# A fused attention and mixture-of-experts layer on eight cores: the hand-written instruction orders of four engines replaced by new ones

## The chip, the cores and the metric

The kernel runs on all 8 cores of one Trainium2 chip, each with its own 512 tokens and no traffic between cores. The time is the device time of the slowest core, in microseconds (us). The profile is of one execution, read on the slowest core, core 5. Its engines are PE (TensorE, matrix products; PEld is its weight load), DVE (VectorE), ACT (ScalarE), POOL (GpSimd) and SP (SyncE, which here issues DMAs).

## The reference

Tokens of width 256, 4096 in all; per token an attention over its own 16 heads of 16, then a routed feed-forward layer with 16 experts of 176 rows and a shared one of 352, all in f32.

```python
x = x + attn(layernorm(x))            # qkv = x @ W_qkv; per token 16x16 scores between heads, softmax, @ W_out + b_out
t = layernorm(x)
s = sigmoid(t @ gate_w.T)             # 16 experts in 4 groups: best 2 groups, then best 4 experts
comb = normalised weights of the 4 chosen experts, 0 elsewhere
g = silu(t @ W1.T) * (t @ W3.T) * comb    # per expert
x = x + g @ W2 + (silu(t @ Ws1.T) * (t @ Ws3.T)) @ Ws2.T
```

## The kernel before

A core's 512 tokens are 4 tiles of 128. Every engine runs its own program, a straight list of steps written by hand with the tile's or group's number as argument; semaphores join the lists. An engine executes its list strictly in order, so a step that waits holds up all behind it. These lists are what the change replaces; the steps themselves stay as they are.

Matrices are split in two, a rounded high half (fp32r) and the low rest, and a product is three passes of two matmuls (high by high, high by low, low by high). The weights come in 25 loads by SP and are split in 43 pieces of at most 512 columns, in the order of their use. ScalarE writes a piece's high half (`split_piece`, L227); the low half is a subtraction, on GpSimd (L411) or, for the pieces named in `LO_ON_VECTOR`, on VectorE (L465). PE waits through counters (`wait_split`) for all pieces up to the one a product needs: 2 for the first product, 37 for up(5, 0), 41 for up(6, 0).

A tile t goes through these steps, named by the function that issues them:

- first norm: statistics, moments, variance (VectorE), inverse_deviation (GpSimd, L417), normalised (VectorE, L507), n1_transposed (PE, L818), n1_hi (ScalarE), n1_lo (VectorE, L512);
- attention: queries_keys and values (PE, L807), their copies queries_keys_out (ScalarE, L241) and values_out (L249), qk_transposed and v_transposed (VectorE, L530 and L538), dots (PE, L855), v_grouped (PE, L865), maximum, shift, score_transposed (VectorE, L543, L548, L554), softmax_exp (ScalarE, L264), attended (PE, L876), divided (VectorE, three instructions to L567), att_transposed (PE), att_hi, att_lo (L516), projection (PE), residual (VectorE, L573);
- second norm, by the same names with argument 1, n2_transposed, n2_hi, n2_lo (L520);
- the gate: router (PE), router_exp (ScalarE, L278, the function Exp), routing (VectorE, 15 steps, L587 to L623);
- the feed-forward layer in 7 groups of rows, numbered k = 7t to 7t + 6: up(k, 0) and up(k, 1) (PE, into h1 and h3), silu(k) (ScalarE, L285, the function Silu), gated(k) (VectorE, L634 and L637), g_transposed(k) (PE, L924), g_split(k) (ScalarE, L292), g_rest(k) (VectorE, L645), down(k) (PE, L941);
- finish(t) (VectorE, L650) and the store.

ScalarE has a table of functions to load whenever Exp follows Silu or the other way round; its copies need none. A load ahead of silu(k) waits for g_transposed(k − 1); one ahead of an Exp waits for nothing that is late. Each of h1, h3, gps and g is one buffer: up(k, 0) waits for silu(k − 1), up(k, 1) for gated(k − 1), g_transposed(k) for gated(k) and g_rest(k − 1).

Of the kernel before, what the change touches and what calls it, by code (L numbers as in the profile page):

```python
# [96 lines left out]
LO_ON_VECTOR = {1, 3, 11, 13, 22, 35}  # L97


def build(nc, x, weights, b_out, out):  # L100
    with ExitStack() as ctx:
# [119 lines left out]
        def _(act):  # L221
# [76 lines left out]
            split_piece(2, 3, 4, 5)  # L298
            queries_keys_out(0)
            split_piece(6)  # L300
            values_out(0)
            split_piece(7, 8, 9, 10, 11)
            values_grouped(0)
            split_piece(12, 13, 14, 15)
            softmax_exp(0)
            split_piece(16)
            n1_hi(1)
            split_piece(17, 18, 19, 20)
            n1_hi(2)
            split_piece(21)  # L310
            queries_keys_out(1)
            split_piece(22)
            n1_hi(3)
            split_piece(23)
            values_out(1)
            split_piece(24)
            att_hi(0)
            split_piece(25, 26, 27, 28, 29, 30)
            values_grouped(1)
            split_piece(31, 32, 33)  # L320
            softmax_exp(1)
            split_piece(34)
            n2_hi(0)
            split_piece(35)
            queries_keys_out(2)
            split_piece(36)
            values_out(2)
            split_piece(37)
            silu(0)
            router_exp(0)  # L330
            split_piece(38, 39)
            att_hi(1)
            split_piece(40, 41, 42)
            values_grouped(2)
            g_split(0)
            silu(1)
            g_split(1)
            silu(2)
            softmax_exp(2)
            queries_keys_out(3)  # L340
            g_split(2)
            silu(3)
            n2_hi(1)
            g_split(3)
            silu(4)
            router_exp(1)
            g_split(4)
            silu(5)
            silu(6)
            g_split(5)  # L350
            att_hi(2)
            silu(7)
            g_split(6)
            values_out(3)
# [4 lines left out]
            softmax_exp(3)  # L359
            n2_hi(2)  # L360
            g_split(9)
            silu(10)
            router_exp(2)
            g_split(10)
            silu(11)
            values_grouped(3)
            g_split(11)
            silu(12)
            silu(13)
            g_split(12)  # L370
            att_hi(3)
            silu(14)
            g_split(13)
            g_split(14)
            silu(15)
            g_split(15)
            silu(16)
            n2_hi(3)
            g_split(16)
            silu(17)  # L380
            router_exp(3)
# [3 lines left out]
            silu(19)  # L385
            silu(20)
            g_split(19)
            silu(21)
# [16 lines left out]
        def _(pool):  # L405
# [32 lines left out]
            split_piece(0, 2)  # L438
            add_bias(0)
            split_piece(4, 5, 6, 7, 8)  # L440
            inverse_deviation(0, 1)
            split_piece(9, 10)
            inverse_deviation(0, 2)
            add_bias(1)
            split_piece(12)
            inverse_deviation(0, 3)
            add_bias(2)
            split_piece(14)
            add_bias(3)
            split_piece(15, 16, 17, 18, 19, 20, 21)  # L450
# [8 lines left out]
        def _(dve):  # L459
# [200 lines left out]
            split_piece(1)  # L660
            n1_lo(0)
            split_piece(3)
            qk_transposed(0)
            statistics(0, 1)
            v_transposed(0)
            moments(0, 1)
            statistics(0, 2)
            maximum(0)
            variance(0, 1)
            shift(0)  # L670
            moments(0, 2)
            score_transposed(0)
# [3 lines left out]
            moments(0, 3)  # L676
            variance(0, 3)
            split_piece(11)
            n1_lo(1)
            normalised(0, 2)  # L680
            split_piece(13)
            normalised(0, 3)
            n1_lo(2)
            divided(0)
            n1_lo(3)
            qk_transposed(1)
            att_lo(0)
            v_transposed(1)
            maximum(1)
            residual(0)  # L690
            shift(1)
            statistics(1, 0)
            score_transposed(1)
            moments(1, 0)
            variance(1, 0)
            split_piece(22)
            normalised(1, 0)
            n2_lo(0)
            divided(1)
            qk_transposed(2)  # L700
            v_transposed(2)
            routing(0, *range(15))
            att_lo(1)
            gated(0)
            maximum(2)
            residual(1)
            g_rest(0)
            gated(1)
            statistics(1, 1)
            shift(2)  # L710
            moments(1, 1)
            score_transposed(2)
            variance(1, 1)
            g_rest(1)
            split_piece(35)
            gated(2)
            normalised(1, 1)
            qk_transposed(3)
            g_rest(2)
            gated(3)  # L720
            n2_lo(1)
            g_rest(3)
            gated(4)
            routing(1, *range(15))
            g_rest(4)
            gated(5)
            divided(2)
            gated(6)
            g_rest(5)
            att_lo(2)  # L730
            gated(7)
            g_rest(6)
# [3 lines left out]
            variance(1, 2)  # L736
            v_transposed(3)
            finish(0)
            g_rest(7)
            gated(8)  # L740
            normalised(1, 2)
            maximum(3)
            shift(3)
            score_transposed(3)
            g_rest(8)
            gated(9)
            n2_lo(2)
            g_rest(9)
            gated(10)
            routing(2, *range(15))  # L750
            g_rest(10)
            gated(11)
            g_rest(11)
            gated(12)
            divided(3)
            gated(13)
            g_rest(12)
            att_lo(3)
            gated(14)
            g_rest(13)  # L760
            residual(3)
            statistics(1, 3)
            finish(1)
            moments(1, 3)
            variance(1, 3)
            g_rest(14)
            normalised(1, 3)
            gated(15)
            g_rest(15)
            gated(16)  # L770
            n2_lo(3)
            g_rest(16)
            gated(17)
            routing(3, *range(15))
            g_rest(17)
            gated(18)
# [361 lines left out]
```

## Time and profile before

| | |
|---|---|
| time, median of 3 runs | 199.29 us (199.19 to 200.67) |
| the profiled execution | 199.24 us, span of core 5 197.5 us (the cores: 195.3 to 197.5) |
| PE busy | 163.8 us, 83% of the span |
| PEld busy | 140.9 us, 71% |
| VectorE busy | 114.1 us, 58% |
| ScalarE busy | 84.3 us, 43% |
| GpSimd busy | 56.7 us, 29% |
| weight traffic | 11.88 MB in SP's queue, all in the first 42 us |

The shares are means over two unlike stages: an opening of some 60 us, in which weights arrive and are split and attention runs for the first tiles, and a rest in which PE works nearly without a break. The granted clock (PEclk in the profile) is a share of 2.4 GHz: 1.00 is 2.4 GHz and 0.50 is 1.2 GHz.

### The profile page before, as it was taken

The numbers are of one execution on the slowest core, as the hardware profiler recorded it, in microseconds if no ns is written. First come the engines' busy times: TensorE is split into PE (matmuls) and PEld (weight loads), VectorE is DVE, ScalarE is ACT, GpSimd is POOL, SyncE is SP. The second block draws the span as 40 slices with busy tenths as digits, with TensorE's granted clock in tenths as the row PEclk, the third lists the DMA queues.
The fourth block names the chain that finished last, engine by engine and source line by source line (L and its number), as shares of the span: only waits on it lengthen the run. The fifth ranks groups of instructions, "written<-read, shape, count | busy, mean of one in ns | idle before, by whom it ended". The sixth has DMA issues, their size and how long they took to land.

```text
span 197.5 us, 3316 instructions; the slowest of 8 cores (195.3 to 197.5 us)
## 1 busy us (share of the span) xinstructions
PE 163.8 (83%) x1264; PEld 140.9 (71%) x1264; DVE 114.1 (58%) x305; ACT 84.3 (43%) x149; POOL 56.7 (29%) x61
## 2 busy tenths in 40 slices
PE   0264294889929997999999899999997998999982
PEld 0153183768718786999878789988886996888881
DVE  6416986786996894565498274627456423333441
ACT  0628767776934265542225754212255111222210
POOL 6359699929990097000000000001000000000000
PEclk9996558557975999999999999999999999999999
DMA  5999999940000000000000000000000000000000
GB/s 104 188 344 307 278 295 332 328 160 3 0 3 0 0 0 0 3 0 3 2 27 3 0 0 0 3 0 27 3 0 2 2 3 0 27 0 0 3 0 27
DMA packets 4784, 12.22 MB, mean 62 GB/s; under 512 B 640, under 2 KB 1920, under 8 KB 4768
## 3 DMA queue, kind: packets, MB, share of 16 engines
q1 hardware_dynamic: 4720, 11.88, 19.7%
q0 software_dynamic: 48, 0.13, 0.9%
q8 instruction: 10, 0.16, 0.3%
q14 instruction: 6, 0.05, 0.1%
HBM read 11.49 MB, written 0.52 MB: 61 GB/s over the span
## 4 chain that ended last, share of the span: by engine, by line
PE 70%; DVE 9%; ACT 8%; DMA 5%; issue 4%; SPq 2%; ACTq 0%; DVEq 0%
PE h L807 31%; PE y L941 19%; PE gps L924 6%; DMA loaded<-weights 5%; PE scores L807 5%; ACT L285 3%; PE scores L855 3%; PE pa L807 3%; PE ops L876 2%; ACT g L285 2%; SPq L206 2%; DVE work L530 1%; DVE work L548 1%; PE pa L818 1%; ACT w_hi L227 1%
## 5 line engine op out<-in xcount | busy, mean ns | idle before, releaser
L807 PE MATMUL h<-w_hi,xt 128*128 128x512 f32 (+2 forms) x224 | 67.8, 388 | 4.2 <-ACT g L285 4.1
L411 POOL TENSOR_TENSOR w_lo<-loaded,w_hi 128x512 fp32r<-128x512 f32 (+3 forms) x37 | 46.1, 1273 | 6.0 <-ACT w_hi L227 6.0
L807 PEld LDWEIGHTS h<-w_hi,xt 128*128 128x128 f32 x224 | 37.8, 191 | 11.6 <-ACT g L285 5.4
L292 ACT ACTIVATE g_hi<-gps 128x512 fp32r<-128x512 f32 (+2 forms) x28 | 15.4, 551 | 64.9 <-PE gps L924 64.9
L645 DVE TENSOR_TENSOR g_lo<-gps,g_hi 128x512 fp32r<-128x512 f32 (+2 forms) x28 | 17.7, 632 | 32.1 <-ACT g_hi L292 32.1
L807 PE MATMUL h<-w_lo,xt 128*128 128x512 f32 (+2 forms) x112 | 32.6, 372 | 0.0
L637 DVE SCALAR_TENSOR_TENSOR g<-g,comb,h 128x176 f32<-128x176 f32 (+6 forms) x88 | 25.1, 342 | 12.8 <-ACT g L285 9.2
L941 PE MATMUL y<-w_hi,g_hi 128*128 128x256 f32 (+1 forms) x100 | 28.7, 287 | 1.5 <-DVE g_lo L645 1.4
L941 PE MATMUL y<-w_lo,g_hi 128*128 128x256 f32 (+1 forms) x100 | 28.1, 281 | 0.0
L941 PE MATMUL y<-w_hi,g_lo 128*128 128x256 f32 (+1 forms) x100 | 28.1, 281 | 0.0
L227 ACT ACTIVATE w_hi<-loaded 128x512 fp32r<-128x512 f32 (+3 forms) x43 | 24.2, 606 | 6.1 <-DMA loaded<-weights 5.9
L417 POOL TENSOR_TENSOR rstd<-var,neg_half 128x1 f32<-128x1 f32 x8 | 4.8, 604 | 72.4 <-DVE var L500 72.4
L285 ACT ACTIVATE g<-h 128x512 f32<-128x512 f32 (+2 forms) x28 | 15.3, 546 | 20.7 <-PE gps L924 20.6
L807 PEld LDWEIGHTS h<-w_lo,xt 128*128 128x128 f32 x112 | 20.6, 191 | 3.5
L941 PEld LDWEIGHTS y<-w_hi,g_hi 128*128 128x128 f32 (+1 forms) x100 | 18.8, 188 | 3.4 <-DVE g_lo L645 2.5
L941 PEld LDWEIGHTS y<-w_lo,g_hi 128*128 128x128 f32 (+1 forms) x100 | 18.8, 188 | 0.7
L941 PEld LDWEIGHTS y<-w_hi,g_lo 128*128 128x128 f32 (+1 forms) x100 | 18.9, 189 | 0.0
L924 PE MATMUL gps<-ident,g 128*128 128x128 f32 (+1 forms) x100 | 15.9, 278 | 0.0
L807 PE MATMUL scores<-w_hi,nt 128*128 128x512 f32 (+1 forms) x32 | 11.5, 467 | 3.7 <-DVE nt L512 2.8
L924 PEld LDWEIGHTS gps<-ident,g 128*128 128x128 f32 (+1 forms) x100 | 12.1, 142 | 0.5
L807 PEld LDWEIGHTS scores<-w_hi,nt 128*128 128x128 f32 x32 | 7.8, 267 | 5.8 <-DVE w_lo L465 3.2
L855 PE MATMUL scores<-work 32*64 32x64 f32 x256 | 7.3, 269 | 5.3 <-DVE work L530 4.9
(93 smaller groups left out, 184.4 us busy)
## 6 DMA issues: line engine op xcount, KB each, us to landing
loaded<-weights SPq DMA_DIRECT2D x18, 512.0 KB, 17.3
loaded<-weights SPq DMA_DIRECT2D x4, 256.0 KB, 6.1
out<-xs SPq DMA_DIRECT2D x4, 128.0 KB, 1.7
xs<-x SPq DMA_DIRECT2D x1, 384.0 KB, 9.1
loaded<-weights SPq DMA_DIRECT2D x1, 192.0 KB, 15.7
xs<-x SPq DMA_DIRECT2D x1, 128.0 KB, 2.9
bias<-b_out POOLq DMA_DIRECT2D x1, 128.0 KB, 6.8
loaded<-weights SPq DMA_DIRECT2D x1, 128.0 KB, 19.9
```

Source lines behind the costliest of these rows:

```text
L206: sp.dma_start(loaded[k][:], weights[:, LOAD_AT[k]:LOAD_AT[k + 1]]).then_inc(load_in[k], 16)
L227: copy(w_hi[:, piece_cols(k)], unsplit(k), ACT.Copy).then_inc(piece_hi, 1)
L285: copy(g[:, :n], h1[:, :n], ACT.Silu).then_inc(silu_done, 1)
L292: copy(g_hi[:r, :n], gps[:r, :n], ACT.Copy).then_inc(ghi_done, 1)
L411: tt(w_lo[:, piece_cols(k)], unsplit(k), w_hi[:, piece_cols(k)].bitcast(F32), ALU.subtract).then_inc(piece_lo_p, 1)
L417: tt(rstd[:, i:i + 1], var[:, i:i + 1], neg_half[:], ALU.pow).then_inc(n_rstd[norm], 1)
L637: last = vec.scalar_tensor_tensor(g[:, c0:c1], g[:, c0:c1], comb[t][:, e:e + 1], h3[:, c0:c1], ALU.mult, ALU.mult)
L645: vec.tensor_tensor(g_lo[:r, :n], gps[:r, :n], g_hi[:r, :n].bitcast(F32), ALU.subtract).then_inc(glo_done, 1)
L807: last = mm(to, left(lp, k), right(rp, k), start=(n == 0 and k == 0), stop=(n == 2 and k == KD - 1))
L855: last = mm(scores[64 * u:64 * u + 64, at:at + ROWS64], qkvt[quarter, 0, four, :], qkvt[quarter, 1, four, :], start=True, stop=True)
L924: last = nc.tensor.transpose(gps[:r, j * P:(j + 1) * P], g[:, j * r:(j + 1) * r], ident[:])
L941: last = mm(y[:, :D], gp[:r, rows], wp[:r, w], start=(grp == 0 and j == 0 and m == 0), stop=(grp == GROUPS - 1 and j == c - 1 and m == 2), ...
```

## The change

The lists of steps of ScalarE, GpSimd, VectorE and PE are written anew; SP's is the same. No step is added or left out. Five of the six pieces whose low half VectorE subtracted go to GpSimd, and piece 42 goes to VectorE.

```diff
-LO_ON_VECTOR = {1, 3, 11, 13, 22, 35}
+LO_ON_VECTOR = {42}
...
             n1_hi(0)
-            split_piece(2, 3, 4, 5)
+            split_piece(2)
             queries_keys_out(0)
...
-            split_piece(23, 24, 25, 26, 27, 28, 29, 30, 31, 32, 33, 34)
+            split_piece(19, 20, 21, 22, 23, 24, 25, 26, 27, 28, 29, 30, 31, 32, 33, 34, 35, 36)
+            split_piece(37, 38, 39, 40, 41)
             inverse_deviation(1, 1)
-            split_piece(36, 37, 38, 39, 40, 41, 42)
...
             up(26, 1)
-            up(27, 0)
             down(25)
             g_transposed(26)
+            up(27, 0)
             up(27, 1)
```

ScalarE near the start, in the order before: behind the first tile's n1_hi (L233) come four pieces, then queries_keys_out(0) (L241, from the bank scores). What a row waits for stands in brackets.

```order
L233 ACTIVATE nt<-pa 128x256 [waits n1_ps]
L227 ACTIVATE w_hi<-loaded 128x512 [waits load_in2]
L227 ACTIVATE w_hi<-loaded 128x512 [waits load_in3]
L227 ACTIVATE w_hi<-loaded 128x32 [waits load_in4]
L227 ACTIVATE w_hi<-loaded 128x512 [waits load_in5]
L241 ACTIVATE work<-scores 128x32x16 [waits masked,qk_ps]
L227 ACTIVATE w_hi<-loaded 128x512 [waits load_in5]
L249 ACTIVATE work<-scores 128x16x16 [waits consts,v_ps]
```

The same place in the new order:

```order
L233 ACTIVATE nt<-pa 128x256 [waits n1_ps]
L227 ACTIVATE w_hi<-loaded 128x512 [waits load_in2]
L241 ACTIVATE work<-scores 128x32x16 [waits masked,qk_ps]
L227 ACTIVATE w_hi<-loaded 128x512 [waits load_in3]
L249 ACTIVATE work<-scores 128x16x16 [waits consts,v_ps]
L227 ACTIVATE w_hi<-loaded 128x32 [waits load_in4]
L227 ACTIVATE w_hi<-loaded 128x512 [waits load_in5] x2
```

queries_keys_out(0) and values_out(0) (L249) moved ahead of pieces that wait for loads 3 to 6.

ScalarE where tile 0 enters the feed-forward layer, before: n2_hi(0) is L272, silu(0) L285, router_exp(0) L278.

```order
L272 ACTIVATE xt<-pa 128x256 [waits n2_ps]
L227 ACTIVATE w_hi<-loaded 128x512 [waits load_in20]
L241 ACTIVATE work<-scores 128x32x16 [waits qkt_done,qk_ps]
L227 ACTIVATE w_hi<-loaded 128x512 [waits load_in20]
L249 ACTIVATE work<-scores 128x16x16 [waits vtt_done,v_ps]
L227 ACTIVATE w_hi<-loaded 128x512 [waits load_in21]
L285 ACT_TABLE_LOAD
L285 ACTIVATE g<-h 128x512 [waits h1_ps]
L278 ACT_TABLE_LOAD
L278 ACTIVATE sig<-pa 128x16 [waits gate_ps]
L227 ACTIVATE w_hi<-loaded 128x512 [waits load_in21]
```

In the new order:

```order
L249 ACTIVATE work<-scores 128x16x16 [waits vtt_done,v_ps]
L227 ACTIVATE w_hi<-loaded 128x512 [waits load_in18] x2
L227 ACTIVATE w_hi<-loaded 128x512 [waits load_in19]
L272 ACTIVATE xt<-pa 128x256 [waits n2_ps]
L227 ACTIVATE w_hi<-loaded 128x512 [waits load_in19]
L227 ACTIVATE w_hi<-loaded 128x512 [waits load_in20] x2
L278 ACTIVATE sig<-pa 128x16 [waits gate_ps]
L227 ACTIVATE w_hi<-loaded 128x512 [waits load_in21]
L285 ACT_TABLE_LOAD
L285 ACTIVATE g<-h 128x512 [waits h1_ps]
L268 ACTIVATE at<-pa 128x256 [waits at_ps]
```

router_exp(0) moved ahead of silu(0), and one of the two table loads here is gone. Further down, router_exp(3), which stood between silu(17) and g_split(17), stands between g_split(19) and silu(21).

VectorE between normalised(1, 0) (L507) and the routing of tile 0 (from L587), before:

```order
L465 TENSOR_TENSOR w_lo<-loaded,w_hi 128x512
L507 TENSOR_SCALAR xm<-xs,mv,rstd 128x256
L520 TENSOR_TENSOR xt<-pa,xt 128x256
L561 STREAM_TRANSPOSE xn<-ops 128x512
L563 RECIPROCAL rden<-xn 128x16
L567 TENSOR_TENSOR att<-xn,rden 128x256
L530 STREAM_TRANSPOSE work<-work 128x16x32 x2
L538 STREAM_TRANSPOSE work<-work 128x16x32
L587 TENSOR_SCALAR sig<-sig 128x16
```

In the new order, where the line numbers are 3 lower:

```order
L551 STREAM_TRANSPOSE work<-work 128x1024
L504 TENSOR_SCALAR xm<-xs,mv,rstd 128x256
L527 STREAM_TRANSPOSE work<-work 128x16x32 x2
L558 STREAM_TRANSPOSE xn<-ops 128x512
L560 RECIPROCAL rden<-xn 128x16
L564 TENSOR_TENSOR att<-xn,rden 128x256
L517 TENSOR_TENSOR xt<-pa,xt 128x256
L540 TENSOR_REDUCE top<-scores 128x16
L584 TENSOR_SCALAR sig<-sig 128x16
```

qk_transposed(2) and divided(1) moved ahead of n2_lo(0), v_transposed(2) moved away, behind gated(1), and maximum(2) came in ahead of the routing.

## Rows read from the trace of the kernel before

**Rows 1.** One stretch: us, PE's busy time and instructions, granted clock, DMA.

```profile
72.42:194.87 122.45, 117.08 (x856) 1.00 0.01 4
```

**Rows 2.** Waits of PE from 72.42 us on: total us, times, longest.

```profile
PE h L807 <- ACT g L285: 3.7, 4, 1.2
PE y L941 <- DVE g_lo L645: 1.4, 2, 0.9
```

**Rows 3.** Timeline, 6 to 18 us: start, duration, engine, line, operation.

```profile
6.99 1.26 POOL L411 TENSOR_TENSOR w_lo<-loaded,w_hi 128x512 fp32r<-128x512 f32 x1 [1.78 <-ACT w_hi L227]
7.47 1.34 DVE L465 TENSOR_TENSOR w_lo<-loaded,w_hi 128x512 fp32r<-128x512 f32 x1 [1.81 <-ACT w_hi L227]
...
11.13 1.48 PE L807 MATMUL scores<-w_hi,nt 128*128 128x512 f32 x4
...
14.90 0.58 ACT L241 ACTIVATE work<-scores 128x512 f32<-128x512 f32 x1
...
15.51 1.94 DVE L530 STREAM_TRANSPOSE work<-work 128x512 f32<-128x512 f32 x2 [1.48 <-ACT work L241]
...
17.50 2.35 PE L855 MATMUL scores<-work 32*64 32x64 f32 x64 [4.31 <-DVE work L530]
```

**Rows 4.** Timeline of VectorE, 23 to 47 us.

```profile
23.61 0.85 DVE L507 TENSOR_SCALAR xn<-xs,mv,rstd 128x256 f32<-128x256 f32 x1
...
30.62 0.42 DVE L512 TENSOR_TENSOR nt<-pa,nt 128x256 fp32r<-128x256 f32 x1 [1.60 <-ACT nt L233]
...
33.86 1.92 DVE L530 STREAM_TRANSPOSE work<-work 128x512 f32<-128x512 f32 x2
...
44.12 1.37 DVE L507 TENSOR_SCALAR xm<-xs,mv,rstd 128x256 f32<-128x256 f32 x1 [0.44 <-POOL rstd L417]
...
46.68 0.42 DVE L520 TENSOR_TENSOR xt<-pa,xt 128x256 fp32r<-128x256 f32 x1 [1.20 <-ACT xt L272]
```

**Rows 5.** Timeline, 50 to 61 us.

```profile
50.90 1.28 ACT L278 ACT_TABLE_LOAD   x1
...
52.41 0.65 DVE L587 TENSOR_SCALAR sig<-sig 128x16 f32<-128x16 f32 x1 [0.23 <-ACT sig L278]
...
58.40 0.78 DVE L623 TENSOR_TENSOR comb<-wsel,wden 128x16 f32<-128x16 f32 x1
...
59.87 0.37 DVE L637 SCALAR_TENSOR_TENSOR g<-g,comb,h 128x160 f32<-128x160 f32 x1
```

**Rows 6.** Groups by shape (busy us, mean ns), then two lines' min/median/max ns.

```profile
L411 POOL TENSOR_TENSOR w_lo<-loaded,w_hi 128x512 fp32r<-128x512 f32 x34 | 43.8, 1316 | 4.6 <-ACT w_hi L227 4.6
L465 DVE TENSOR_TENSOR w_lo<-loaded,w_hi 128x512 fp32r<-128x512 f32 x6 | 6.1, 1013 | 6.0 <-ACT w_hi L227 6.0
L602 DVE TENSOR_SCALAR gsel<-left x4: 170/171/1322, 54.2 to 148.6; 128x4 f32<-128x4 f32 x4
L507 DVE TENSOR_SCALAR xm<-xs,mv,rstd x4: 403/408/1367, 44.1 to 136.4; 128x256 f32<-128x256 f32 x4
```

**Rows 7.** The chain that ended last: start, us, engine, tile, line, instructions.

```profile
69.64 1.39 PE scores L807 x6
71.03 1.39 PE h L807 x6
72.42 1.42 PE y L941 x12
73.83 0.45 PE gps L924 x4
...
95.29 0.72 PE pa L807 x6
...
118.09 0.44 PE ops L865 x4
```

**Rows 8.** Two stretches: us, PE's busy time, granted clock, DMA.

```profile
55.00:56.00 1.00, 0.31 (x3) 1.00 0.06 16
...
57.00:58.00 1.00, 0.00 (x0) 0.55 0.00 0
```

More of the change, by code:

```diff
@@ L736, in _ @@
             variance(1, 2)
+            normalised(1, 2)
+            g_rest(11)
+            gated(12)
+            n2_lo(2)
+            g_rest(12)
+            gated(13)
+            routing(2, *range(15))
             v_transposed(3)
[L738 to L741, printed above, removed]
+            gated(14)
+            g_rest(13)
             maximum(3)
             shift(3)
+            g_rest(14)
+            finish(1)
             score_transposed(3)
[L745 to L754, printed above, removed]
+            gated(15)
+            g_rest(15)
             divided(3)
-            gated(13)
-            g_rest(12)
+            gated(16)
+            g_rest(16)
+            gated(17)
             att_lo(3)
-            gated(14)
-            g_rest(13)
+            g_rest(17)
+            gated(18)
             residual(3)
             statistics(1, 3)
-            finish(1)
             moments(1, 3)
             variance(1, 3)
-            g_rest(14)
             normalised(1, 3)
[L768 to L776, printed above, removed]
             g_rest(18)
             gated(19)
+            n2_lo(3)
+            g_rest(19)
             gated(20)
-            g_rest(19)
+            routing(3, *range(15))
+            g_rest(20)
             gated(21)
-            g_rest(20)
             finish(2)
@@ L957, in _ @@
             n1_transposed(3)
+            dots(1)
             att_transposed(0)
-            dots(1)
+            v_grouped(1)
             projection(0)
-            v_grouped(1)
             queries_keys(2)
             values(2)
+            attended(1)
             n2_transposed(0)
-            attended(1)
+            dots(2)
+            router(0)
             up(0, 0)
-            router(0)
             up(0, 1)
+            att_transposed(1)
             up(1, 0)
-            att_transposed(1)
-            dots(2)
-            v_grouped(2)
-            projection(1)
             g_transposed(0)
@@ L984, in _ @@
             up(3, 1)
-            n2_transposed(1)
+            down(2)
             up(4, 0)
-            down(2)
             g_transposed(3)
             up(4, 1)
-            router(1)
+            projection(1)
             down(3)
@@ L994, in _ @@
             up(5, 1)
-            attended(2)
+            n2_transposed(1)
             down(4)
@@ L1004, in _ @@
             g_transposed(6)
-            projection(2)
+            v_grouped(2)
+            queries_keys(3)
             up(8, 0)
-            values(3)
             down(6)
@@ L1025, in _ @@
             up(11, 1)
-            v_grouped(3)
+            projection(2)
             down(10)
@@ L1034, in _ @@
             g_transposed(12)
+            router(2)
             up(13, 1)
-            att_transposed(3)
             up(14, 0)
+            values(3)
             down(12)
@@ L1040, in _ @@
             g_transposed(13)
-            projection(3)
+            dots(3)
+            v_grouped(3)
             up(15, 0)
@@ L1049, in _ @@
             up(16, 1)
-            n2_transposed(3)
+            attended(3)
+            down(15)
             up(17, 0)
-            down(15)
             g_transposed(16)
             up(17, 1)
-            router(3)
+            att_transposed(3)
             up(18, 0)
@@ L1059, in _ @@
             up(18, 1)
+            projection(3)
+            down(17)
             up(19, 0)
-            down(17)
             g_transposed(18)
             up(19, 1)
+            n2_transposed(3)
+            down(18)
             up(20, 0)
-            down(18)
             g_transposed(19)
+            router(3)
             up(20, 1)
```

155 lines of the change are left out of this document (77 added, 78 removed).

## The prediction

> **What bounds the kernel now.** Read the spans first: the forecast is about the slowest core, and all rows here are of that one, core 5. Its span is 197.5 us inside an execution of 199.24 us, so 1.74 us lie around the span; 199.24 stands 0.05 under the median of the three runs, and I take it as the base. Next the stretch table. From 72.42 us, where the second product of group 3 of tile 0 begins its way down, to PE's last matmul at 194.87 us PE is busy for 117.08 of 122.45 us at granted clock 1.00 [rows 1]. There PE is the bound: an order can win no more than the 5.37 us in which it stands. The waits name 3.7 us of them (PE waits for silu, four times) and 1.4 us (for the low half of g, in the tail) [rows 2]. Before 72 us the timeline tells the opposite: PE stands, and a chain of small steps on VectorE, ScalarE and GpSimd decides. So the change lives or dies by when the opening hands tile 0 to PE, and I walk that chain, row by row, in the new order. In the walk a duration is that of the same step in the trace.
>
> **The opening, step by step.** *First product.* Piece 1's low half moves from VectorE, where it ended at 8.81, to GpSimd behind piece 0: 6.99 + 1.26 + 1.28 = 9.5 instead of 9.3 for the product's start, 0.3 us lost [rows 3]. The product's last matmul then ends near 12.4 (the row of four at 11.13 holds two of it). ScalarE's copy of queries and keys stood behind piece 5 and began at 14.90; now it stands behind piece 2 and starts at 12.45, ends at 13.05, and the two transposes (1.94) at 15.0. The dots start at 15.05, not 17.50 [rows 3]: 2.45 us won. VectorE now does statistics, moments and variance (0.7) ahead of the values' transpose, which costs 0.2 of it behind the dots; normalised(0, 1) starts at 21.4, not 23.61 [rows 4].
>
> *Tile 1.* From 21.4: normalise 0.85, transposes 0.65, attended(0) 1.95, product 2.9, two copies 1.0, and n1_lo(2) begins near 28.9, not 30.62. Pieces 11 and 13 on VectorE are gone here, but it also waited beside them, so I count nothing for them. What counts is the next swap: the transposes of queries and keys now follow n1_lo(2) directly and start at 29.3, not 33.86, with divided(0) and n1_lo(3) behind them instead of ahead [rows 4]. The 4.5 us are not all kept. Behind the dots VectorE must still do those two and the values' transpose: 31.3 + 1.7 + 0.45 + 1.05 = 34.5, then maximum 1.25, att_lo 0.4, shift 1.25, the projection's end at 37.75, residual, statistics, moments, variance 1.25 and a transpose 1.25: normalised(1, 0) at 40.3, not 44.12 [rows 4]. 3.8 us won.
>
> *What is late next.* The transpose of the second norm now stands behind attended(1), and its ScalarE copy behind softmax_exp(1), two copies and three pieces (40.3 + 1.05 + 1.0 + 1.9 = 44.3); on VectorE n2_lo(0) stands behind two transposes (42.05 to 44.0) and divided(1) (1.7): 45.7, not 46.68 [rows 4]. Only 1.0 us is left, and the rest is turned into work done early (divided(1), the transposes, dots(2)).
>
> *The gate.* Before, silu(0) with a table load and then the load of Exp (1.28) stood ahead of the router's exp; routing began at 52.41, released by it [rows 5]. Now the exp comes before silu(0), with its table still in place. PE does dots(2) at 44.05 to 46.4 and the router to 47.4; exp ends 47.6; VectorE's maximum(2), newly ahead of the routing, ends 47.7. Routing starts at 47.75: 4.65 us earlier. It takes 58.40 + 0.78 − 52.41 = 6.77 us as before, since GpSimd still splits beside it. att_lo(1) moves behind gated(0), another 0.3 saved: gated(0) ends at 55.4, not 60.24 [rows 5].
>
> **The port.** Five pieces change engine, 6 on VectorE to 1, 37 on GpSimd to 42. A piece took 1.013 us on VectorE and 1.316 on GpSimd [rows 6], so GpSimd gets 5 × 1.3 = 6.5 us more and ends not at 59 with seven pieces still open, but with the 41st at about 39.7 + 23 × 1.29 = 69.4. The pieces are wanted late: up(5, 0) needs 37 of them near 75, and the 37th is done at 39.7 + 18 × 1.29 = 62.9. GpSimd's queue hides the move, so its cost on the path is nothing; without that cover it is rival 3. In the Trainium skill, "GPSIMD Engine Reference", 4.1 Engine selection, two-input elementwise work belongs on VectorE, being about 2× slower on GpSimd; that rule speaks against the move and would book 6.5 us for 3.4 saved, if GpSimd set the end.
>
> What VectorE loses to GpSimd shows in the same instructions: gsel takes 0.171 us alone and 1.322 beside a running piece, the normalise 0.408 and 1.367 [rows 6]. Products out of PSUM (g, g_lo, shift) do not stretch. "SBUF — State Buffer", Who interferes with whom, in the Trainium skill calls the port an exclusive lock held for a whole instruction, with the later engine fully blocked; the trace agrees, 1.15 us being within one piece. The walk keeps the stretched durations as measured. The bound above: nine such instructions lie on the chain (two normalises, two attention divisions, five of the routing), and if each lost a whole piece of 1.27 us beyond its own time, the chain would be some 5.9 us longer. Below: without a piece beside it gsel alone would give back 1.15 us, but GpSimd's queue has no gap there.
>
> **From gated(0) to 72 us.** From 55.45 PE does, in the new order, g_transposed(0), up(1, 1), up(2, 0), down(0), g_transposed(1), up(2, 1), up(3, 0): 0.45 + 1.39 + 1.39 + 1.42 + 0.45 + 1.39 + 1.39 = 7.9 us by the full-clock rows [rows 7], end 63.3. But PE will have stood since 52.05 (up(0, 0) from 47.4, two more products and a transpose), 3.4 us; in the trace PE stopped at 55.3 and the granted clock was at 0.55, so mostly at the lower level of 1.2 GHz, from 57 on [rows 8]; the first two steps at half clock add 1.84, end 65.1. I take 65.0 and keep 63.3 for the low end. Old: 72.42. Silu(1) no longer needs a table there. Of the 7.4 us won PE pays back what it had done by then and now has not: queries_keys(3) 1.39, projection(1) 0.72, v_grouped(2) 0.44, together 2.55 [rows 7]. Net 4.85.
>
> **After 72 us.** Of the four waits for silu (3.7 us) three were table loads of 1.28 us. Loads fall from 14 to 12 by the order of ScalarE's functions, and the new order puts PE work beside the silu that follows a load: silu(3) is done 0.25 us before PE arrives at up(4, 0), silu(7) has v_grouped(2) and queries_keys(3) ahead of it, silu(14) dots(3) and v_grouped(3). One gets worse: router_exp(3) moved behind silu(20), so silu(21)'s load, which waits for g_transposed(20), stands between that and up(22, 0): 0.75 + 1.28 = 2.0 us. In the tail up(27, 0) moves behind g_transposed(26) and covers the low half there; 0.9 of the 1.4 us stays [rows 2]. New stands by the same walk: 0.7 at g_transposed(15) (maximum, shift and a transpose, 3.7 us, ahead of gated(15)), three of 0.1 where normalised(1, t) waits ahead of g_rest. Sum 3.9, not 5.37 [rows 1]: 1.45 won.
>
> **Sum.** 4.85 + 1.45 = 6.3: 199.24 − 6.3 = **192.9 us**, span 191.2.
>
> **The rivals.** (1) *The port takes it back.* With VectorE's pieces gone, every port instruction meets a GpSimd that never rests. Half the bound, 2.9 us, gives 195.8; all of it 198.8 (5.9 us). For it: 1.37 against 0.41 in the normalise. Against: GpSimd was as dense in the routing before. (2) *The late stage gives back.* Five places have margins under 0.4 us (down(4), down(7), down(11), down(18), g_transposed(15)); if each slips by one g_rest of 0.7, 3.5 us: 196.4. (3) *Slower: GpSimd's queue.* inverse_deviation(1, 1) now stands behind piece 41, not 34. VectorE waits for it at normalised(1, 1) with g_rest(4) and gated(5) behind, and PE at down(4). It is due at 75.3; the pieces end at 69.4. Each 0.1 us more per piece moves that by 2.3 us. From 0.53 more, 1.85 us a piece, the whole gain is gone; at 2.0 a piece the end is 16.3 later, the wait 10.4, the time 203.3. Against: the mean is 1.316 [rows 6]. The rule of "GPSIMD Engine Reference" in the Trainium skill would lead here.
>
> **Chances.** Forecast 0.74, port 0.12, late stage 0.09, queue 0.05. Within the forecast the clock (63.3 or 65.1) and half a microsecond on either side give 190.5 to 194; half the port's bound and the late stage reach 196.6. Range 190.5 to 196.6. About 1% is what measurement can tell: faster by more (under 197.3) 0.84, within 0.11, slower 0.05.
>
> **What would show it.** The dots of tile 0 at 15, routing(0) near 47.8 and still 6.8 us long, gated(0) ending near 55.4, up(3, 0) ending at 63 to 65, GpSimd's 41st piece near 69.4, 12 table loads, one wait of about 2 us at up(22, 0), and PE busy for about 119.6 us after up(3, 0). The forecast is wrong if routing(0) starts after 50, if the port instructions of the chain lengthen, or if PE after 65 us stands for more than 5 us.

## The result and the profile after

| | before | after |
|---|---|---|
| time, median | 199.37 us (199.19 to 200.67, 4 runs) | 191.96 us (191.66 to 192.63, 4 runs) |
| ratio | | 0.9619, 95% interval 0.957 to 0.9669 |
| profiled execution, span of its slowest core | 199.24 us, 197.5 us (core 5) | 192.63 us, 190.9 us (core 4) |
| PE, VectorE, ScalarE, GpSimd busy | 163.8, 114.1, 84.3, 56.7 us | 161.1, 109.1, 81.8, 61.5 us |

The time fell by 3.8%. Medians and ranges are of all runs, while ratios leave out runs in a slower state, those more than 1.5% above the fastest run of the same kernel among them. All rows of after in this section are of core 4. VectorE's, TensorE's and GpSimd's line numbers are 3, 8 and 3 lower than before.

First the opening, in the timeline of all engines (start, duration, engine, line, operation, and in brackets the idle time before it and what ended that). These rows answer to [rows 3 to 5].

```profile
15.14 1.47 PE L847 MATMUL scores<-work 32*64 32x64 f32 x64 [1.39 <-DVE work L527]
...
20.57 0.84 DVE L504 TENSOR_SCALAR xn<-xs,mv,rstd 128x256 f32<-128x256 f32 x1
...
28.21 1.93 DVE L527 STREAM_TRANSPOSE work<-work 128x512 f32<-128x512 f32 x2
...
39.66 0.53 DVE L504 TENSOR_SCALAR xm<-xs,mv,rstd 128x256 f32<-128x256 f32 x1
...
45.24 0.41 DVE L517 TENSOR_TENSOR xt<-pa,xt 128x256 fp32r<-128x256 f32 x1
...
46.79 0.93 DVE L584 TENSOR_SCALAR sig<-sig 128x16 f32<-128x16 f32 x1
...
48.86 0.17 DVE L599 TENSOR_SCALAR gsel<-left 128x4 f32<-128x4 f32 x1
...
51.90 0.79 DVE L620 TENSOR_TENSOR comb<-wsel,wden 128x16 f32<-128x16 f32 x1
...
53.04 0.37 DVE L634 SCALAR_TENSOR_TENSOR g<-g,comb,h 128x160 f32<-128x160 f32 x1
...
53.46 0.66 PE L916 MATMUL gps<-ident,g 128*128 128x128 f32 x4 [2.21 <-DVE g L634]
```

The first step, dots(0), starts at 15.14 (15.05 forecast), and every later one comes a little ahead of its forecast: normalised(0, 1) at 20.57 (21.4), qk_transposed(1) at 28.21 (29.3), normalised(1, 0) at 39.66 (40.3), n2_lo(0) at 45.24 (45.7), routing(0) at 46.79 (47.75). The routing, up to the end of comb at 52.69, takes 5.9 us and not 6.77: gsel slipped in at 0.17 us, where it took 1.32 on core 5 before [rows 6]. Gated(0) ends at 53.41, 2.0 us ahead of the forecast 55.4 and 6.8 ahead of before [rows 5]. GpSimd's timeline over the same time and on:

```profile
38.76 28.29 POOL L408 TENSOR_TENSOR w_lo<-loaded,w_hi 128x512 fp32r<-128x512 f32 x23
73.90 0.79 POOL L414 TENSOR_TENSOR rstd<-var,neg_half 128x1 f32<-128x1 f32 x1 [6.85 <-DVE var L497]
```

The 41st piece is done at 67.05 (69.4 forecast), and inverse_deviation(1, 1) then waits 6.85 us for its variance: the queue hides the moved pieces.

Then the rest. Stretches (us, busy time and instructions of PE, PEld, DVE, ACT and POOL, granted clock, DMA), from the end of up(3, 0) to PE's last matmul, and around up(22, 0); they answer to [rows 1].

```profile
63.20:188.30 125.10, 120.75 (x873) 106.39 (x871) 63.71 (x207) 43.51 (x76) 5.74 (x7) 0.99 0.01 4
157.00:158.00 1.00, 0.77 (x2) 0.67 (x3) 0.51 (x2) 0.46 (x2) 0.00 (x0) 0.63 0.00 0
158.00:159.00 1.00, 1.00 (x4) 0.81 (x3) 0.63 (x2) 0.00 (x0) 0.00 (x0) 0.50 0.00 0
159.00:160.00 1.00, 1.00 (x4) 0.71 (x4) 0.00 (x0) 0.00 (x0) 0.00 (x0) 0.50 0.00 0
160.00:161.00 1.00, 1.00 (x8) 1.00 (x6) 0.00 (x0) 0.00 (x0) 0.00 (x0) 0.67 0.00 0
161.00:162.00 1.00, 1.00 (x9) 0.92 (x8) 0.42 (x1) 0.36 (x1) 0.00 (x0) 1.00 0.00 0
```

PE's waits from 63 us on (total, times, longest), answering to [rows 2]:

```profile
PE h L799 <- ACT g L285: 2.2, 2, 2.0
PE y L933 <- DVE g_lo L642: 1.8, 5, 0.9
```

And the chain that ended last, around the longest of these waits (start, us, engine, tile, line, instructions):

```profile
152.56 1.05 PE y L933 x9
153.62 1.37 PE h L799 x6
154.99 0.23 PE gps L916 x2
...
155.29 0.08 ACT L285
155.37 1.21 issue
156.58 0.61 ACT g L285
...
157.23 2.93 PE h L799 x6
160.16 1.00 PE y L933 x6
```

The old waits for a table load are gone, and the one forecast at up(22, 0) is there with its 2.0 us. What was not forecast stands behind it: the granted clock falls to 0.50, the lower level of 1.2 GHz, after PE has stood for 2.02 us. The six matmuls of up(22, 0) take 2.93 us, where the same six of up(21, 1) took 1.37, and the six of down(20) 1.00, where nine took 1.05 just before, so six some 0.70. Together that is 1.56 + 0.30 = 1.86 us. The clock is down in this place on six of the eight cores; cores 1 and 6 stand for the same 2.02 us and keep 1.00.

### The profile page after: what moved, and what is told of

It is laid out like the page before. It is cut to its first block, busy times and chain, and to the rows that moved or that the text cites. A ratio compares the mean times of both kernels' runs of the same rounds, so it can differ in the third digit from the quotient of the medians.

```text
span 190.9 us, 3313 instructions; the slowest of 8 cores (187.2 to 190.9 us)
## 1 busy us (share of the span) xinstructions
PE 161.1 (84%) x1264; PEld 138.8 (73%) x1264; DVE 109.1 (57%) x300; ACT 81.8 (43%) x147; POOL 61.5 (32%) x66
## 4 chain that ended last, share of the span: by engine, by line
PE 70%; DVE 15%; issue 6%; ACT 4%; DMA 2%; POOL 1%; SPq 0%; ACTq 0%; DVEq 0%
PE h L799 34%; PE y L933 20%; PE gps L916 6%; PE scores L799 3%; PE pa L799 3%; DVE work L527 2%; PE ops L868 2%; DMA loaded<-weights 2%; DVE g_lo L642 2%; DVE top L540 2%; ACT g_hi L292 1%; DVE work L551 1%; DVE work L535 1%; POOL w_lo L408 1%; PE scores L847 1%
## 5 line engine op out<-in xcount | busy, mean ns | idle before, releaser
L408 POOL TENSOR_TENSOR w_lo<-loaded,w_hi 128x512 fp32r<-128x512 f32 (+2 forms) x42 | 51.1, 1254 | 4.1 <-ACT w_hi L227 4.1
L799 PEld LDWEIGHTS h<-w_hi,xt 128*128 128x128 f32 x224 | 38.3, 194 | 8.7 <-ACT g L285 4.3
L799 PE MATMUL h<-w_lo,xt 128*128 128x512 f32 (+2 forms) x112 | 33.1, 377 | 0.0
L227 ACT ACTIVATE w_hi<-loaded 128x512 fp32r<-128x512 f32 (+3 forms) x43 | 23.6, 606 | 2.1 <-DMA loaded<-weights 1.8
L285 ACT ACTIVATE g<-h 128x512 f32<-128x512 f32 (+2 forms) x28 | 15.3, 545 | 7.8 <-PE gps L916 7.6
L527 DVE STREAM_TRANSPOSE work<-work 128x512 f32<-128x512 f32 x8 | 7.8, 1051 | 6.2 <-ACT work L241 6.2
```

Source lines behind the costliest of these rows:

```text
L227: copy(w_hi[:, piece_cols(k)], unsplit(k), ACT.Copy).then_inc(piece_hi, 1)
L285: copy(g[:, :n], h1[:, :n], ACT.Silu).then_inc(silu_done, 1)
L408: tt(w_lo[:, piece_cols(k)], unsplit(k), w_hi[:, piece_cols(k)].bitcast(F32), ALU.subtract).then_inc(piece_lo_p, 1)
L527: vec.transpose(qkvt[:, s].rearrange("p t h -> p h t"), qkv[:, s]).then_inc(qkt_done, 1)
L799: last = mm(to, left(lp, k), right(rp, k), start=(n == 0 and k == 0), stop=(n == 2 and k == KD - 1))
```

## The experiments

All times are compared with runs of the kernel before on the same chip in the same sitting (its median was 199.7 to 200.3 us there), so a ratio says more than a time. For the opening one table serves several runs. It has the mean over the eight cores of each profile, with the latest core in brackets: the start of routing(0), the end of gated(0), and the start of g_transposed(1), by which TensorE has taken over.

| kernel | routing(0) starts | gated(0) ends | g_transposed(1) starts |
|---|---|---|---|
| before | 51.41 (52.41) | 59.01 (60.24) | 66.46 (67.63) |
| old orders, gate moved | 51.97 (53.52) | 59.86 (61.70) | 66.58 (68.22) |
| old orders, ScalarE's opening new | 51.49 (51.97) | 58.65 (59.25) | 65.08 (66.18) |
| the same, VectorE's opening new too | 51.86 (54.09) | 58.63 (60.70) | 65.46 (67.69) |
| after | 46.97 (47.64) | 53.40 (54.56) | 58.91 (60.20) |
| after, the six pieces back on VectorE | 47.52 (48.41) | 53.75 (54.39) | 58.97 (59.81) |
| after, GpSimd held | 46.68 (48.18) | 52.09 (53.91) | 57.95 (59.71) |
| after, held and load early | 46.71 (47.67) | 51.57 (53.29) | 57.29 (59.07) |

My theory A was that the orders carry the gain, through the steps of the walk, and that the moved pieces cost and bring nothing. Theory B was that the pieces carry it.

**The pieces alone.** The kernel before, with its six pieces on GpSimd and 42 on VectorE. (The change moves all six of them and not five, as the text on it says; five is the net.)

```diff
-LO_ON_VECTOR = {1, 3, 11, 13, 22, 35}
+LO_ON_VECTOR = {42}
```

> The old orders with only the engine of the pieces changed as in the new kernel: 1, 3, 11, 13, 22 and 35 go from VectorE to GpSimd, 42 the other way. Theory A (the order carries the gain, the pieces are hidden either way): 198.8 to 200.0 us, routing(0) still starts at 52 us within 0.6. Rival B (the 6 us that VectorE no longer spends on pieces, and no longer waits for the port, are the gain): 194 to 196.5 us, routing(0) at 47 to 49.

Measured: 200.36 us, ratio 1.0001 (0.9969 to 1.0032). In the old orders the pieces bring nothing; routing(0) starts at 51.62 us on the mean core, where before it was 51.41.

**The same pieces, taken back.** The changed kernel with the six pieces on VectorE again:

> The new orders with the six pieces 1, 3, 11, 13, 22 and 35 back on VectorE, at the places among its steps where the old order had them, and 42 back on GpSimd. Theory A (order): at most 1.5 us lost, 192 to 193.5 us. Rival B (freeing VectorE): 195.5 to 198 us.

Measured: 195.43 us, ratio 0.976 (0.9686 to 0.9835), some 2.8 us above the changed kernel by the two ratios, more than theory A allowed. Yet up to g_transposed(1) the opening is that of the changed kernel, as the table's row says: there the orders carry the gain, with the pieces on either engine. The loss lies behind it and on one core: core 5 has a span of 193.3 us, the seven others 189.2 to 190.9, no more than the changed kernel's latest. The timeline of core 5 shows one instruction:

```profile
53.95 11.68 POOL L408 TENSOR_TENSOR w_lo<-loaded,w_hi 128x512 fp32r<-128x512 f32 x10
...
61.69 4.50 DVE L462 TENSOR_TENSOR w_lo<-loaded,w_hi 128x512 fp32r<-128x512 f32 x1
67.27 0.65 PE L921 MATMUL gps<-ident,g 128*128 128x128 f32 x4 [2.56 <-DVE g L634]
```

Piece 35 took 4.50 us on VectorE, gated(2) stood behind it, and PE behind that. So I tried that piece by itself.

**Piece 35 alone.**

```diff
-LO_ON_VECTOR = {42}
+LO_ON_VECTOR = {35, 42}
...
             score_transposed(2)
             g_rest(1)
+            split_piece(35)
             gated(2)
```

> The changed kernel with one piece alone, number 35, taken back from GpSimd to VectorE, behind g_rest(1). With all six pieces back the time was 195.4 us, and on the slowest core this piece took 4.50 us while GpSimd's pieces ran. If that one piece carries the loss: 193.5 to 196 us, slow on the cores where the piece is over 2 us. The rival, that the loss comes of the other five, early ones (1, 3, 11, 13, 22): 191.7 to 192.7 us, as the changed kernel.

Measured: 195.21 us (192.13 to 196.28), 2.4% under the 199.96 of before in this sitting, where the changed kernel is 3.8% under. (The ratio, 0.9665, 0.958 to 0.975, counts only the two fastest of the six runs, so I go by the median.) The one piece carries the loss. In the traced run, core by core, it took 1.82, 1.18, 4.98, 4.76, 1.60, 1.83, 1.03 and 1.56 us; cores 2 and 3 have spans of 193.5 and 193.4 us, the six others 186.9 to 189.9. Of the other five runs, which have no trace, four also have cores above 192.3 us; the fifth, at 192.13 us, has none above 190.4. The timeline of core 2:

```profile
59.75 5.72 POOL L408 TENSOR_TENSOR w_lo<-loaded,w_hi 128x512 fp32r<-128x512 f32 x5
...
61.05 4.98 DVE L462 TENSOR_TENSOR w_lo<-loaded,w_hi 128x512 fp32r<-128x512 f32 x1
...
65.95 1.11 DVE L634 SCALAR_TENSOR_TENSOR g<-g,comb,h 128x32 f32<-128x32 f32 x4
67.11 0.69 PE L917 MATMUL gps<-ident,g 128*128 128x128 f32 x4 [3.06 <-DVE g L634]
```

GpSimd's last piece ends at 65.47, and VectorE's ends 0.56 us later. On core 5 of the run before it was 65.63 and 0.56 again. So on these cores VectorE's piece came through only when GpSimd's queue ran out, behind some four pieces (five took 5.72 us); on the others it lost 0.4 to 1.3 us, at most one piece. What decides between the two is open. Behind PE's stand, 3.06 us on core 2 and 2.83 on core 3, the granted clock is at 0.50 from 68 to 71 us on both, which adds to the loss.

**The first copies alone.** The kernel before, with queries_keys_out(0) and values_out(0) ahead of the pieces on ScalarE:

```diff
-            split_piece(2, 3, 4, 5)
+            split_piece(2)
             queries_keys_out(0)
-            split_piece(6)
+            split_piece(3)
             values_out(0)
-            split_piece(7, 8, 9, 10, 11)
+            split_piece(4, 5, 6, 7, 8, 9, 10, 11)
```

> The old orders with one edit on ScalarE: queries_keys_out(0) and values_out(0) ahead of pieces 3 to 11, as in the new kernel. VectorE's piece 3 still stands ahead of the first transposes and ends near 14.4, so the dots of tile 0 can start at 16.4, not 17.5. If the opening is one chain that hands on what it wins: 1.1 us less, 198.3 us, and routing(0) 1.1 earlier. If a later queue takes it up (ScalarE's table loads at the gate): routing(0) within 0.3 of 52.4 and the time within 0.5 of 199.4.

Measured: 199.76 us, ratio 0.9993 (0.997 to 1.0015): nothing. On the mean of the eight cores the first transposes start 1.0 us earlier than before and normalised(0, 1) 1.2, but n1_lo(1) only 0.3, and n1_lo(2) 0.2 later: the first step is won and lost again. VectorE's timeline on the slowest core, 0:

```profile
14.01 1.92 DVE L530 STREAM_TRANSPOSE work<-work 128x512 f32<-128x512 f32 x2
...
21.86 0.85 DVE L507 TENSOR_SCALAR xn<-xs,mv,rstd 128x256 f32<-128x256 f32 x1
...
26.66 0.42 DVE L512 TENSOR_TENSOR nt<-pa,nt 128x256 fp32r<-128x256 f32 x1 [2.02 <-ACT nt L233]
```

Here n1_lo(1) waits for n1_hi(1), which in ScalarE's old list stands behind piece 15, softmax_exp(0) and piece 16, and piece 15 waits 2.02 us for its load:

```profile
24.12 0.63 ACT L227 ACTIVATE w_hi<-loaded 128x512 fp32r<-128x512 f32 x1 [2.02 <-DMA loaded<-weights]
```

**The gate alone.** The kernel before, with router ahead of up(0, 0) on PE and router_exp(0) ahead of silu(0) on ScalarE:

```diff
+            router_exp(0)
             silu(0)
-            router_exp(0)
...
+            router(0)
             up(0, 0)
-            router(0)
```

> The old orders with one edit at the gate: the router's product ahead of up(0, 0) on PE and router_exp(0) ahead of silu(0) on ScalarE, as in the new kernel. Theory as the prediction put it (the exp behind two table loads sets the start of the routing): exp near 49.2, routing(0) near 49.4, 196.3 us. Rival (VectorE's own queue, with divided(1) and three transposes of tile 2 ending at 52.2 ahead of the routing, sets it as much): routing(0) stays at 52.2 to 52.4 and the time at 198.6 to 199.3, 0.4 of it from one table load less ahead of silu(1).

Measured: 198.82 us, ratio 0.9938 (0.9908 to 0.9968), and its profile (199.81 us, one of its longer runs) has no earlier start at all, as the table's second row says; where the 0.6% come from is open. VectorE's timeline on the slowest core, 0, says why:

```profile
50.43 2.01 DVE L530 STREAM_TRANSPOSE work<-work 128x512 f32<-128x512 f32 x2
52.27 1.07 DVE L538 STREAM_TRANSPOSE work<-work 128x512 f32<-128x512 f32 x1
53.18 1.01 DVE L587 TENSOR_SCALAR sig<-sig 128x16 f32<-128x16 f32 x1
```

The routing no longer waits for the exp, as it did [rows 5]; it starts right behind VectorE's own transposes. The exp and VectorE's queue came due at the same time, and taking away one leaves the other.

**ScalarE's opening, then VectorE's too.** First ScalarE's whole list up to the last piece as in the changed kernel, with the other three engines as before; then with it VectorE's list up to gated(0), except that v_transposed(2) stays ahead of the routing and maximum(2) behind gated(0), and the router ahead of up(0, 0). In the second, for instance, ScalarE has

```diff
             softmax_exp(0)
-            split_piece(16)
+            split_piece(12)
             n1_hi(1)
```

and VectorE

```diff
             normalised(0, 2)
-            split_piece(13)
+            split_piece(11)
             normalised(0, 3)
             n1_lo(2)
+            qk_transposed(1)
+            split_piece(13)
             divided(0)
             n1_lo(3)
-            qk_transposed(1)
```

> The kernel before, with ScalarE's order of the opening alone (all up to the last piece) as in the changed kernel; VectorE, TensorE, GpSimd and the whole late stage as before. With queries_keys_out(0) and values_out(0) alone moved, n1_hi(1) stood behind piece 16 and took the gain back (ratio 0.9993). If ScalarE's queue is what held the opening: n1_lo(1) no longer waits for n1_hi(1), routing(0) starts 1.5 to 3 us earlier than the 50.5 to 52.4 us of before, and the time is 196.3 to 197.8 us. The rival, that VectorE's own order sets the start: routing(0) within 0.7 us of before and 198.6 to 199.8 us.

> The run with ScalarE's new opening, and with it VectorE's order of the opening as in the changed kernel, but for v_transposed(2), which stays ahead of routing(0), and maximum(2), which stays behind gated(0); the six pieces stay on VectorE, and TensorE has the router ahead of up(0,0). Late stage as before. If the orders of the two engines together make the opening: routing(0) at 47 to 49 us, and 193.8 to 195.8 us (the late stage of before stays). The rival, that TensorE's order or the pieces on VectorE still hold it: routing(0) after 49.5 us and 196 to 198.5 us.

Measured: 197.61 us, ratio 0.9854 (0.9805 to 0.9903), and 198.44 us, ratio 0.9916 (0.9882 to 0.995). In the first, the time is within what ScalarE's queue was to give, but not by the step that I named: routing(0) starts when it did (51.49), and 1.4 us of gain show only at g_transposed(1); the rest of the 2.9 us of the ratio isn't traced (the spans of the slowest cores in the two profiles, 196.0 and 197.5 us, differ by 1.5). In the second the forecast failed: two engines' new lists are no better than one's. TensorE's timeline on core 0 of the second:

```profile
34.83 1.19 PE L883 MATMUL pa<-perm,att 128*128 128x128 f32 x4 [4.61 <-DVE att L563]
...
39.98 0.80 PE L803 MATMUL pa<-w_hi,at 128*128 128x256 f32 x2 [1.68 <-DVE at L512]
```

and on core 0 of the changed kernel:

```profile
30.19 1.74 PE L847 MATMUL scores<-work 32*64 32x64 f32 x64 [1.34 <-DVE work L527]
32.83 1.19 PE L879 MATMUL pa<-perm,att 128*128 128x128 f32 x4 [0.91 <-DVE att L564]
35.10 0.80 PE L799 MATMUL pa<-w_hi,at 128*128 128x256 f32 x2 [0.22 <-DVE at L513]
```

In the old list of PE att_transposed(0) stands ahead of dots(1). With VectorE's new list the transposes for dots(1) are ready early, but the division that att_transposed(0) needs comes later, and PE stands 4.61 us for it with dots(1) behind. VectorE's maximum(1) then starts at 38.37, 2.69 us late by its own wait. In the changed kernel dots(1) goes first, at 30.19. Piece 13, which in this run is on VectorE ahead of that division, takes 1.63 us within that stand; but with all four lists new and the six pieces back on VectorE routing(0) starts at 47.52, so the pieces by themselves don't hold the start. The lists of two engines are not enough, and those of all four win the opening; that it is TensorE's list which was missing is read from these rows, as no run changes it by itself.

**The load early.** The changed kernel; silu waits for g_transposed(k − 1) first and for its own product last. The table load then starts when the product is done, and no longer when the transpose is:

```diff
+                at_least(act, gt_ps, k)
                 act.wait_ge(h1_ps, k + 1)
-
-                at_least(act, gt_ps, k)
```

> The new kernel with the two waits of silu in the other order, so that a table load ahead of a silu waits for its h1 product and no longer for the transpose before it. If the 2.0 us in which PE stands at up(22, 0) also pull its clock down to half for the 3 us behind (six of eight cores show it), both go: 1.3 + 1.8 = 3.1 us, 188.9 us, and the granted clock stays 1.00 from 150 to 165 us. If the fall of the clock has another cause: 1.3 us, 190.7. If the loads are hidden anyway: 192.0.

Measured: 189.11 us (188.2 to 189.61), ratio 0.9455 (0.9425 to 0.9485), against 0.9619 some 3.3 us less. ScalarE's and TensorE's timeline of core 1, the slowest:

```profile
151.07 1.28 ACT L284 ACT_TABLE_LOAD   x1 [0.54 <-PE h L798]
153.67 0.60 ACT L284 ACTIVATE g<-h 128x512 f32<-128x512 f32 x1 [1.32 <-PE gps L915]
...
154.32 0.73 PE L798 MATMUL h<-w_hi,xt 128*128 128x512 f32 x2 [0.69 <-ACT g L284]
```

The stand fell from 2.02 to 0.69 us, and the clock stayed at 1.00 on all eight cores: 1.33 + 1.86 = 3.2 us by the rows of core 4, about the whole difference.

**Work between.** The changed kernel with down(19) between g_transposed(20) and up(22, 0); the load stays where it was:

```diff
-            down(19)
...
             g_transposed(20)
+            down(19)
             up(22, 0)
```

> The new kernel with one step moved on PE: down(19) stands between g_transposed(20) and up(22, 0), so that 1.05 of the 2.0 us of standing is covered and the load stays as late as it was. If a shorter standing keeps the clock up: 1.05 + 1.8 = 2.9 us, 189.1 us. If the clock falls at 1 us of standing as well: 190.9. It tells standing and table load apart.

Measured: 189.9 us, ratio 0.9501 (0.9471 to 0.9531), 2.4 us less than after where 2.9 were expected; the intervals hold both. PE now stands 0.95 us (up(22, 0) at 155.90), and the stretch from 150 to 165 us on the slowest core, 0, has

```profile
150.00:165.00 15.00, 14.05 (x82) 11.89 (x83) 7.90 (x35) 6.17 (x10) 0.00 (x0) 1.00 0.03 11
```

where the changed kernel on core 4 has

```profile
150.00:165.00 15.00, 12.97 (x68) 10.94 (x68) 7.08 (x33) 5.38 (x9) 0.00 (x0) 0.89 0.03 11
```

On all eight cores it is at 1.00 here. The load is as late as it was, so it is the length of the stand and not the load that goes with the fall. Even so a stand of 2 us doesn't always bring it: in the four traces with this stand (the changed kernel, the pieces back, piece 35 and GpSimd held) the clock fell behind it on 21 of 32 cores. Behind the stands of 0.69 to 1.22 us in this stretch, in this run, in the changed kernel's two runs with the early load and in the kernel before, it fell on none of 32. What decides on the 11 cores is open.

**The early load in the kernel before.** The same edit there, where three of PE's four waits for silu on core 5 [rows 2] have a table load ahead of that silu; they are of 1.09, 0.65 and 1.22 us, and the fourth, without a load, of 0.75:

> The old kernel with the two waits of silu in the other order. Three of its four waits of PE for silu are table loads of 1.28 us: if the prediction priced them rightly, 2.5 to 3 us less, 196.4 to 197 us, and one wait of 0.7 left. If they are hidden or come back elsewhere: 199.0 to 199.6.

Measured: 199.8 us, ratio 0.9993 (0.9969 to 1.0016). PE's waits for silu are 3.6 us in four times, where before had 3.7. The timeline, slowest core 2:

```profile
75.12 0.60 ACT L291 ACTIVATE g_hi<-gps 128x512 fp32r<-128x512 f32 x1 [2.07 <-PE gps L923]
75.74 1.28 ACT L284 ACT_TABLE_LOAD   x1
...
77.77 0.70 PE L806 MATMUL h<-w_hi,xt 128*128 128x512 f32 x2 [1.09 <-ACT g L284]
```

In the old list the copy of g_hi stands ahead of the load on ScalarE and waits for the same transpose, so that the load can't start earlier whatever it waits for itself. In the new list silu(21) has router_exp(3) ahead of it, which is done early. My expectation had not looked at what stands ahead of the load.

**GpSimd held.** The changed kernel; GpSimd waits ahead of piece 25 until routing(0) has written comb, so that VectorE routes alone:

```diff
-            split_piece(19, 20, 21, 22, 23, 24, 25, 26, 27, 28, 29, 30, 31, 32, 33, 34, 35, 36)
+            split_piece(19, 20, 21, 22, 23, 24)
+            pool.wait_ge(comb_done, 1)
+            split_piece(25, 26, 27, 28, 29, 30, 31, 32, 33, 34, 35, 36)
```

> The new kernel with one more wait: GpSimd stops ahead of piece 25 until the routing of tile 0 is done. If GpSimd's pieces are what stretches the routing, it takes 3.2 us and not 5.9 to 6.5, g_transposed(0) starts when up(1, 0) ends, 2.2 us earlier, and the clock stays up there: 188.5 to 189.8 us. Rival: the pieces held back by 5 us come too late (inverse_deviation(1, 1) behind piece 41, due near 71 and ready near 71): 192 to 195 us.

Measured: 192.49 us, ratio 0.9613 (0.9583 to 0.9642): no gain that can be told from the changed kernel's 0.9619. The routing did get short. VectorE's timeline of core 0:

```profile
45.97 0.17 DVE L586 TENSOR_SCALAR sig<-sig 128x16 f32<-128x16 f32 x1
...
47.28 0.17 DVE L601 TENSOR_SCALAR gsel<-left 128x4 f32<-128x4 f32 x1
...
48.94 0.18 DVE L622 TENSOR_TENSOR comb<-wsel,wden 128x16 f32<-128x16 f32 x1
50.27 0.52 DVE L633 TENSOR_TENSOR g<-g,h 128x352 f32<-128x352 f32 x1 [1.16 <-PE h L801]
```

It takes 3.15 us, against 5.9 on core 4 of the changed kernel, so GpSimd's pieces beside it do cost some 2.75 us there. But gated(0) then waits for TensorE's product (0.96 to 2.03 us over the cores), so that its end moves only 1.3 us on the mean core and 0.65 on the latest, and the time goes by the slowest core: the mean span of the cores falls by 1.0 us (189.7 to 188.7), that of the slowest by 0.1 (190.9 to 190.8). The rival, that the held pieces come too late, isn't what keeps the time up, though the time lies in its range: on all eight cores inverse_deviation(1, 1) still waits 0.9 to 2.4 us for its variance.

**Both.** The early load and the held GpSimd together:

> The changed kernel with both single edits: silu's wait for its own product put last, so that the table load goes ahead of the stand (189.1 us alone), and GpSimd's queue held ahead of piece 25 until routing(0) has written comb (192.5 us alone). If the edits add up: 188.6 to 189.2 us, no table load in a stand, routing(0) unstretched (gpick to comb under 4.5 us on the cores), and TensorE at granted clock 1.00 from 65 to 165 us on all eight cores. The rival, that the held pieces come too late once the late stage is shorter: 189.3 to 190.5 us, with a wait of TensorE's up rounds for a GpSimd piece, or inverse_deviation(1,1) behind piece 41, somewhere from 60 to 75 us.

Measured: 188.52 us (188.35 to 189.13), ratio 0.9421 (0.9385 to 0.9458). It is the fastest version, 5.8% under before and 2.1% under the changed kernel; from the early load alone its interval doesn't part it. The granted clock is at 1.00 on all eight cores from 65 to 165 us.

## Why the prediction was right, and where it was wrong

The time, 192.9 us forecast and 191.96 measured (192.63 in the profiled run), and its reason, the earlier hand-over to TensorE, held. That the time came out so near is luck: two misses, 1.8 us in the opening and 1.6 in the late stage, went against each other: up(3, 0) ended at 63.20 and not at 65.0, and PE then took 125.1 us and not 123.5.

- *The walk to gated(0): right in its order, too cautious in size.* The order alone brings it: the pieces alone bring nothing, and with the pieces back on VectorE gated(0) still ends at 53.75 us on the mean core (53.40 without them, 59.01 before). Routing(0) came 0.96 us earlier than forecast and took 5.9 us and not 6.77. The step "as before, since GpSimd still splits beside it" was mis-sized: which of the five routing instructions meet a piece changes with the phase, and gsel met none.
- *The gate: wrong in its cause.* The prediction had the exp behind two table loads set the start of the routing, because the trace named it as the releaser after 0.23 us of waiting [rows 5]. With the exp early and the rest old, the start didn't move; VectorE's transposes were due just as late. Nor did the new lists of ScalarE and VectorE move it while PE kept dots(1) behind att_transposed(0). The walk counted this right, since it moved all lists at once, but the gain can't be booked to the gate.
- *The port: its bound held on the chain, but its premise is no general bound.* That an instruction loses at most a whole piece holds for the nine on the chain (gsel, the worst, lost 1.16 us on core 0 of the changed kernel), and the rival built on it didn't come: the routing took 5.3 to 6.5 us over the eight cores, where before it took 5.6 to 7.0. It does not hold for piece 35 on VectorE, which lost up to 4.4 us (4.98 against the 0.55 it needed once GpSimd had stopped). The changed kernel keeps clear of this: VectorE's only piece, 42, stands behind GpSimd's 41st. "Nothing" for the move was right for GpSimd's queue, and too little credit: piece 35 left on VectorE gives back 1.4% of the time. Two figures there lack their working, and neither enters the sum: 3.4 us saved by the move (rows 6 give 5 × 1.013 = 5.1), and 5.9 us for the bound (nine whole pieces are 11.4 us, and what the walk held of them already isn't given). The Trainium skill, "SBUF — State Buffer", Who interferes with whom, has one engine hold the shared ports for a whole instruction with the other blocked. The trace agrees on 13 of 16 cores, with at most 1.29 us lost; on three the block lasts through about four GpSimd instructions, and the measurement decides.
- *From gated(0) to up(3, 0): right on the slowest core.* Forecast 9.6 us with two steps at half clock; measured 53.41 to 63.20, 9.8 us, with the granted clock at 0.50 from 55 to 58 us. PE had stood 2.21 us there and not 3.4. Core 6 shows the same fall; on the six other cores the clock is at 1.00 in this place.
- *The late stage: the stand at up(22, 0) was mis-sized.* Forecast 2.0 us, and it stands 2.02; but it costs 3.9 with the clock behind it, 1.9 more than the sum had. PE's busy time after up(3, 0) was 120.75 us and not 119.6, less than the slow clock adds; where the other 0.7 us were saved is open. The other stands add up to 2.0 us, where 1.9 was forecast, but not by the places named: the 0.7 at g_transposed(15) didn't come, and five of 0.15 to 0.36 did, besides the 0.93 in the tail. There are 12 table loads.
- *The rivals.* GpSimd's queue ended 6.85 us before anything waited for it. The late stage gave back 1.6 us, mostly by the clock and not by the small margins that the rival named.

## What to carry to other kernels

A releaser with a short wait (0.23 us here) can be just the last of several things due at the same time; before booking a gain to it, ask what is next. With four in-order engines, one or two new lists won little here (ratios of 0.9854 and 0.9916), where all four, with the pieces moved, gave 0.9619. When a wait can't be removed, look at which of an instruction's waits the work ahead of it hangs on, and at what stands ahead of it in its queue: swapping two waits was worth 3.3 us where nothing stood ahead, and nothing where a copy did. Price a stand of TensorE of 2 us with the half clock that may stand behind it.

## What the runs showed of the hardware

- A VectorE subtraction of 128x512 with both operands in SBUF (piece 35, the six pieces back and this piece by itself), started while GpSimd ran its own subtractions back to back, took 0.98 to 1.84 us on 13 of 16 cores of two kernels and 4.50 to 4.98 us on three, ending 0.55 us after GpSimd's last.
- PE stood 2.02 us after some 90 us of nearly unbroken work, and the granted clock was at 0.50 for some 3 us behind it on six of eight cores of the changed kernel, and on 21 of 32 cores of the four traces with this stand. After stands of 0.69 and 0.95 us in the same place it stayed at 1.00 on all eight.
- At silu(21), of the two waits of one ScalarE instruction, the one written last is what its table load waited for: with the transpose last the load began at the transpose, with the product last at the product, 2.6 us before the ACTIVATE that it serves.
